# Start-up of a fused latent-attention and FFN kernel: a semaphore for each attention weight, folding that begins with batch 0's activations, constant rows by GpSimd's DMAs, early k stacks by ScalarE's DMAs

## The chip, the cores and the metric

One core of one Trainium2 chip runs the whole program. The metric is the device time of one execution in microseconds (us), as the median over runs.

## The reference

x is 16 batches of 256 tokens by 256 channels, with 16 heads of width 16 and a latent width of 64.

```python
k_eff = (Wdq.T @ Wuq.T @ Wuk)          # folded: Wuk^T (Wuq Wdq) maps x's latent to the keys
v_eff = (Wuv.T @ Wo.T)                 # folded
c_kv = x @ Wdkv.T
scores = (q @ k_eff) @ c_kv.T / sqrt(16), causal, softmax
x = layernorm(x + attention(x))
x = layernorm(x + gelu(x @ mxfp4(up) + up_bias) @ mxfp4(down) + down_bias)
```

The up and down weights (256 x 1024 and 1024 x 256) are quantised to MXFP4 in blocks of 32 inside the kernel.

## The kernel before

**Two blocks.** The first block does attention and the quantising; the second does the FFN over eight units of 512 rows. The change touches only the first.

**The steady order.** Attention is a hand-written pipeline over batches. Each engine runs `step(i, s)` for s from -2 (SyncE and GpSimd from -3) to 16, with a loop for the middle, and each step has twelve places `u` = 0 to 11. In step s an engine works on five batches at once: `old` (s-1), `now` (s), `nxt` (s+1), `far` (s+2) and `farther` (s+3). Every engine runs its list in order and waits on counting semaphores.

- `farther`: at u = 5 TensorE transposes x (`x_transposes`), ScalarE copies it out (`save_xT`); at u = 7 TensorE does the `down_projection` (it waits on `xT_saved`) and ScalarE saves its high part (`save_cc`); at u = 8 VectorE takes the low part (`cc_low_part`), and SyncE stacks the two with two DMAs (lines 295 and 297), on which the projections wait (`cc_stacked`).
- `far`: at u = 0 and 2 TensorE projects q and k. Each is split into three bf16 parts: ScalarE makes the high part (`hi_part`, line 588, at u = 0 and 2), VectorE the rest (`rest_part`, line 782), ScalarE the middle part (`mid_part`, line 593, at u = 3 for q and u = 4 for k), GpSimd the low part (line 694). SyncE copies the parts into the stacks `q_stk` and `k_stk`, 12 DMAs of 128 KB a batch (line 288): three for q's high part, three for k's, then two and two, then one and one.
- `nxt`: the first scores are made (TensorE), and their maxima reduced by VectorE (`maxima`, line 754). `now`: the second scores with the maxima in them, then exponentials (ScalarE) and values (TensorE).

**Step -2** therefore holds the projections of batch 0 and the x transposes and down projection of batch 1. **Step -1** holds batch 0's first scores, the projections of batch 1 and the down projection of batch 2. On TensorE the first score group of a step stands ahead of that step's projection of q, and the down projection at u = 7 stands ahead of score groups 8 to 11.

**The prologue** stands ahead of the steps. SyncE issues all loads (lines 245 to 256): seven attention weights and vectors and batch 0's x, batch 1's x, then the two FFN matrices of 1 MB each and a broadcast bias. All seven count on one semaphore, `w_loaded`. TensorE waits for all of them and for VectorE's three doubling copies (line 899), makes all fold transposes, then batch 0's x transposes, the first fold product (into bank 3), batch 0's down projection, and two more fold products. VectorE copies each result out (line 903) and makes the low parts of the folded weights (line 917 for q's). ScalarE ends its prologue with `fill_rows`: three DMAs that fill three constant rows of each k stack (line 534). GpSimd only makes constants.

Of the kernel before, what the change touches and what calls it, by code (L numbers as in the profile page):

```python
# [28 lines left out]
P = 128  # L29
# [16 lines left out]
def mk_layer(nc, x, Wdq, Wuq, Wdkv, Wuk, Wuv, Wo, up_w, up_b, dn_w, dn_b, out):  # L46
# [35 lines left out]
    with ExitStack() as top:  # L82
# [3 lines left out]
        def sem(name):  # L86
            return top.enter_context(nc.semaphore(name))
# [12 lines left out]
        wq_dn = w_q[:, CC * F:].rearrange("p (f c) -> p f c", c=C)  # L100


        w_loaded = sem("w_loaded")
        ffn_loaded = sem("ffn_loaded")
        const_made = sem("const_made")
        rows_set = sem("rows_set")
# [65 lines left out]
        with ExitStack() as pa:  # L172
# [67 lines left out]
            with nc.Block() as block:  # L240

                @block.sync
                def _(sp):

                    sp.dma_start(wd[0:L, :], Wdq).then_inc(w_loaded, 16)
                    sp.dma_start(wd[L:2 * L, :], Wdkv).then_inc(w_loaded, 16)
                    sp.dma_start(wuq2[:, :, 0:L], Wuq.rearrange("(c p) l -> p c l", p=P)).then_inc(w_loaded, 16)
                    sp.dma_start(x_in[0][:], x_v[:, 0:TB, :]).then_inc(x_loaded[0], 16)
                    sp.dma_start(wuk2[:, :, 0:L], Wuk.rearrange("(c p) l -> p c l", p=P)).then_inc(w_loaded, 16)
                    sp.dma_start(wuv2[:, :, 0:L], Wuv.rearrange("(c p) l -> p c l", p=P)).then_inc(w_loaded, 16)  # L250
                    sp.dma_start(wo, Wo.rearrange("(c p) m -> p c m", p=P)).then_inc(w_loaded, 16)
                    sp.dma_start(up_b_rows[:], up_b.rearrange("(f p) -> f p", p=P)).then_inc(w_loaded, 16)
                    sp.dma_start(x_in[1][:], x_v[:, TB:2 * TB, :]).then_inc(x_loaded[1], 16)
                    sp.dma_start(w_raw[:, 0:CC * F], up_w.rearrange("(c p) f -> p c f", p=P)).then_inc(ffn_loaded, 16)
                    sp.dma_start(w_raw[:, CC * F:], dn_w.rearrange("(f p) c -> p f c", p=P)).then_inc(ffn_loaded, 16)
                    sp.dma_start(dn_bias[:], dn_b.partition_broadcast(P)).then_inc(ffn_loaded, 16)

                    def live(i, c):
                        return i is not None or 0 <= c < NB

                    def step(i, s):

                        if live(i, s + 3) and not (i is None and s + 3 < 2):
                            b = Batch(i, s + 3)
                            if b.after(3):
                                sp.wait_ge(xT_ready, b.n - 2)
                            sp.dma_start(x_in[b.m][:], x_v[:, bass.ds(b.n * TB, TB), :]).then_inc(x_loaded[b.m], 16)

                        if live(i, s):
                            b = Batch(i, s)  # L270
                            if b.after(3):
                                sp.wait_ge(resid_done, (b.n - 2) * TB)
                            sp.dma_start(xr[b.m][:], x_v[:, bass.ds(b.n * TB, TB), :]).then_inc(xr_loaded[b.m], 16)

                            sp.wait_ge(nmT_saved, b.n + 1)
                            sp.dma_start(q_stk[b.m][MROW:ROWS, :, :], nmT[:, :]).then_inc(nmax_loaded[b.m], 16)

                        if live(i, s + 2):
                            b = Batch(i, s + 2)
                            if b.after(3):  # L280

                                sp.wait_ge(s2_ready, (b.n - 2) * U)
                            for part, (qs, ks) in enumerate(((q_hi, k_hi), (q_mid, k_mid), (q_lo, k_lo))):
                                for done, names, parts, stk in ((qs, Q_PARTS, qp, q_stk), (ks, K_PARTS, kp, k_stk)):
                                    sp.wait_ge(done, b.n + 1)
                                    for r in range(NPROD):
                                        if names[r] == part:
                                            sp.dma_start(
                                                stk[b.m][r:MROW:NPROD, :, :].rearrange("d (h c) t -> d h (c t)", c=CC),
                                                parts[part][:, :, :].rearrange("p c t -> p (c t)")).then_inc(stk_loaded[b.m], 16)  # L290

                        if live(i, s + 3):
                            b = Batch(i, s + 3)
                            sp.wait_ge(cc_rest, b.n + 1)
                            sp.dma_start(cc2[b.m][L:2 * L, 0, :].bitcast(F32),
                                         cc_low[0:L, :].bitcast(F32)).then_inc(cc_stacked[b.m], 16)
                            sp.dma_start(cc2[b.m][0:L, 1, :].bitcast(F32),
                                         cc_low[L:2 * L, :].bitcast(F32)).then_inc(cc_stacked[b.m], 16)

                    for s in range(-3, 4):  # L300
                        step(None, s)
                    with sp.Fori(0, 3) as i:
                        for s in range(4, 7):
                            step(i, s)
                    for s in range(13, 17):
                        step(None, s)

                @block.tensor
                def _(pe):
# [168 lines left out]
                                values(now, 1)  # L478


                    pe.wait_ge(const_made, 6)
                    pe.wait_ge(w_loaded, 7 * 16)

                    for c in range(CC):
                        nc.tensor.transpose(bank[0][:, c * P:(c + 1) * P], wd[:, c * P:(c + 1) * P], ident[:])
                    last = nc.tensor.transpose(bank[0][:, C:C + FC], up_b_rows[:], ident[0:FC, 0:FC])
                    last.then_inc(fold_ps, 1)
                    for c in range(CC):
                        last = nc.tensor.transpose(bank[1][:, c * P:(c + 1) * P], wuq2[:, c, :], ident[:])
                    last.then_inc(fold_ps, 1)  # L490
                    for j in range(CC):
                        for m in range(CC):
                            last = nc.tensor.transpose(bank[2][:, m * C + j * P:m * C + (j + 1) * P],
                                                       wo[:, j, m * P:(m + 1) * P], ident[:])
                    last.then_inc(fold_ps, 1)

                    x_transposes(Batch(None, 0))

                    pe.wait_ge(fold_sb, 2)
                    for m in range(CC):  # L500
                        last = mm(bank[3][:, m * C:(m + 1) * C], wuqT[0:L, m * P:(m + 1) * P], wd[0:L, :])
                    last.then_inc(fold_ps, 1)
                    down_projection(Batch(None, 0))

                    pe.wait_ge(fold_sb, 3)
                    for m in range(CC):
                        last = mm(bank[6][:, 0:C], wuv2[:, m, :], woT[:, m, :], start=m == 0, stop=m == CC - 1)
                    last.then_inc(fold_ps, 1)
# [17 lines left out]
                def _(act):  # L526
                    def live(i, c):
                        return i is not None or 0 <= c < NB

                    def fill_rows():  # L530

                        act.wait_ge(rows_set, ROWS_SET)
                        for t in range(3):
                            act.dma_start(k_stk[t][MROW:ROWS, :, :],
                                          ones_k[:].unsqueeze(1).to_broadcast([3, H, T])).then_inc(ones_set, 16)

                    def exponentials(b, u):
                        act.wait_ge(s2_ready, b.n * U + (u + 1))
# [65 lines left out]
                    def step(i, s):  # L604
# [6 lines left out]
                        for u in range(U):  # L611
# [13 lines left out]
                                save_v(nxt)  # L625
                            if u == 4 and has_far:
                                mid_part(far, k_r, k_rest, kp[1], k_mid)
                            if u == 5 and has_farther:
                                save_xT(farther)
                            if u == 6 and has_old:  # L630
# [24 lines left out]
                    for c in range(CC):  # L655
                        nc.scalar.activation(wk2[0][:, c], heads_inner(bank[7][:, 0:C])[:, c],
                                             ACT.Copy).then_inc(fold_high, 1)
                    fill_rows()

                    for s in range(-2, 4):  # L660
                        step(None, s)
# [7 lines left out]
                def _(pool):  # L669
# [15 lines left out]
                    for t in range(3):  # L685
                        pool.memset(v_sb[t][:, :, :, D:D + 1], 1.0).then_inc(rows_set, 1)
                        pool.memset(v_sb[t][:, :, :, D + 1:BLK], 0.0).then_inc(rows_set, 1)

                    def live(i, c):
                        return i is not None or 0 <= c < NB  # L690
# [49 lines left out]

                @block.vector
                def _(dve):
                    nc.vector.memset(nm_part[:], 0.0).then_inc(const_made, 1)

                    def live(i, c):
                        return i is not None or 0 <= c < NB
# [147 lines left out]
                            split_nmax(nxt, 3)  # L894
                            split_nmax(nxt, 4)

                    dve.wait_ge(w_loaded, 7 * 16)
                    for t in (wuq2, wuk2, wuv2):
                        nc.vector.tensor_copy(t[:, :, L:2 * L], t[:, :, 0:L]).then_inc(const_made, 1)

                    def copy(dst, src, n):
                        dve.wait_ge(fold_ps, n)
# [4 lines left out]
                        return t.rearrange("p (c h d) -> p c d h", c=CC, h=HC)  # L907

                    copy(wdT[:], bank[0][:, 0:C].rearrange("p (c l) -> p c l", c=CC), 1)
                    nc.vector.tensor_copy(up_bias[:], bank[0][:, C:C + FC])  # L910
                    copy(wuqT, bank[1][:, 0:C], 2)
                    copy(woT, bank[2][:, :].rearrange("p (c j) -> p c j", c=CC), 3)
                    copy(foldT, bank[3][:, :].rearrange("p (c j) -> p c j", c=CC), 4)

                    dve.wait_ge(fold_high, 2)
# [365 lines left out]
```

## Time and profile before

| | us |
|---|---|
| median of 3 runs | 470.05 (466.49 to 470.09) |
| the profiled execution | 468.87 |
| its span | 466.9 |
| TensorE busy | 416.6 (89%) |
| VectorE busy | 357.3 (77%) |
| ScalarE busy | 297.4 (64%) |
| GpSimd busy | 160.5 (34%) |
| DMA engines, share of the span | 32.3% for SyncE's queue |

The span runs from the first to the last instruction; 1.97 us of the profiled execution's time lie around it. Busy time is an average over parts with different limits, so the prologue (up to about 19 us) and steps -2 and -1 (to about 45 us) are read by themselves. The first block ends near 314 us. In a timeline a row is: start, duration, engine, line, what is written from what, count, and in brackets how long the engine had been idle and what released it. Engines with a q (SPq, ACTq) are their sequencers issuing DMAs.

### The profile page before, as it was taken

How to read it: one execution, taken by the hardware profiler on the slowest of the kernel's cores; microseconds unless marked ns; L12 is line 12 of the kernel's file. 1: busy time of each engine (PE TensorE's matmuls, PEld its weight loads, DVE VectorE, ACT ScalarE, POOL GpSimd, SP SyncE). 2: the span in 40 equal slices, each digit the busy share in tenths (PEclk: the TensorE clock that was granted, in tenths of full speed). 3: DMA queues.
4: the chain of work that ended last, by engine and by line, in shares of the span. 5: the costliest groups of instructions: out<-in, count | busy, mean ns of one | idle time of the engine just before them, and what ended most of it. 6: DMA issues, size and time to landing. Idle time of an engine off the chain costs nothing. (4 is left out here: it accounts for less than half of the span.)

```text
span 466.9 us, 12179 instructions
## 1 busy us (share of the span) xinstructions
PE 416.6 (89%) x4149; PEld 323.2 (69%) x4149; DVE 357.3 (77%) x888; ACT 297.4 (64%) x535; POOL 160.5 (34%) x299
## 2 busy tenths in 40 slices
PE   2658899999999999999999989767999999999980
PEld 2436677777777777777777766436899888788870
DVE  1327888899889889888888988577566886786776
ACT  1313686787786677768768666645777667667650
POOL 4011332432433333233243341234006347347451
PEclk9957999999999999999999999996999999999995
DMA  6356544544554553454464351000000100110112
GB/s 192 124 157 192 140 118 137 155 135 106 153 153 118 159 137 112 138 148 118 123 165 128 83 148 26 4 2 0 2 0 1 45 18 32 45 45 0 45 46 91
DMA packets 46863, 43.64 MB, mean 93 GB/s; under 512 B 5201, under 2 KB 46569, under 8 KB 46825
## 3 DMA queue, kind: packets, MB, share of 16 engines
q1 hardware_dynamic: 46672, 43.08, 32.3%
q8 instruction: 22, 0.36, 0.3%
q10 hardware_dynamic: 153, 0.07, 0.1%
q14 instruction: 16, 0.13, 0.1%
HBM read 11.21 MB, written 4.19 MB: 33 GB/s over the span
## 5 line engine op out<-in xcount | busy, mean ns | idle before, releaser
L754 DVE TENSOR_REDUCE nmax<-bank 128x4 f32<-128x512 f32 x192 | 130.6, 687 | 36.2 <-PE bank L311 35.2
L545 ACT ACTIVATE p<-bank 128x512 f32<-128x512 f32 x192 | 112.9, 595 | 57.0 <-PE bank L311 53.9
L311 PE MATMUL bank<-k_stk,q_stk 96*128 96x128 bf16 x768 | 76.7, 223 | 1.2 <-DVE nmax L754 1.2
L311 PEld LDWEIGHTS bank<-k_stk,q_stk 96*128 96x128 bf16 x768 | 55.6, 99 | 29.1 <-issue 9.9
L311 PE MATMUL bank<-q_stk,k_stk 99*128 99x128 bf16 x768 | 73.9, 218 | 0.5 <-ACT p L545 0.5
L1076 ACT ACTIVATE h_f<-bank,up_bias 128x512 f32<-128x512 f32 x64 | 44.0, 688 | 38.6 <-PE bank L1039 37.4
L1187 DVE TENSOR_TENSOR h_lo<-h_f,h_hi 128x512 fp32r<-128x512 f32 x64 | 53.0, 836 | 20.2 <-ACT h_hi L1084 20.1
L311 PEld LDWEIGHTS bank<-q_stk,k_stk 99*128 99x128 bf16 x768 | 56.5, 97 | 16.1 <-ACT p L545 0.7
L1049 PE MATMUL bank<-w_q,h_hi 128*128 128x256 f32 x256 | 66.0, 292 | 1.1 <-DVE h_lo L1187 0.9
L1049 PE MATMUL bank<-w_q,h_lo 128*128 128x256 f32 x256 | 63.9, 280 | 0.0
L311 PE MATMUL bank<-mask_qk,ident_bf 128*128 128x512 bf16 x128 | 50.3, 393 | 8.3 <-DMA k_stk<-k_part 7.2
L311 PE MATMUL bank<-p,v_sb 128*32 128x256 f32 (+1 forms) x1024 | 54.8, 332 | 0.0
L1039 PE MATMUL bank<-x1T_hi,w_q 128*128 128x512 f32 x128 | 51.7, 404 | 1.5 <-DVE x1T_lo L1182 1.5
L1049 PEld LDWEIGHTS bank<-w_q,h_hi 128*128 128x128 f32 x256 | 48.1, 188 | 6.9 <-DVE h_lo L1187 3.6
L311 PE MATMUL bank<-mask_kq,ident_bf 128*128 128x512 bf16 x128 | 49.0, 382 | 4.0 <-DMA q_stk<-nmT 2.6
L1039 PE MATMUL bank<-x1T_lo,w_q 128*128 128x512 f32 x128 | 51.6, 403 | 0.0
L694 POOL TENSOR_TENSOR q_part<-q_r,q_part 128x512 bf16<-128x512 f32 x16 | 18.6, 1161 | 91.9 <-ACT q_part L593 91.9
L1049 PEld LDWEIGHTS bank<-w_q,h_lo 128*128 128x128 f32 x256 | 48.2, 188 | 1.9
L1084 ACT ACTIVATE h_hi<-h_f 128x512 fp32r<-128x512 f32 x64 | 40.5, 632 | 2.0
L700 POOL TENSOR_TENSOR resid<-yn,xr 128x256 f32 (+1 forms) x32 | 23.2, 728 | 48.0 <-DVE yn L807 48.0
L311 PEld LDWEIGHTS bank<-p,v_sb 128*32 128x32 f32 x1024 | 26.7, 109 | 17.7 <-ACT p L545 0.2
L710 POOL TENSOR_TENSOR qt_y<-qt_y,qt_m 128x256 f32<-128x256 f32 x16 | 11.6, 727 | 55.3 <-DVE qt_y L853 55.3
(142 smaller groups left out, 693.8 us busy)
## 6 DMA issues: line engine op xcount, KB each, us to landing
q_stk<-q_part SPq DMA_DIRECT2D x96, 128.0 KB, 2.4
k_stk<-k_part SPq DMA_DIRECT2D x96, 128.0 KB, 2.4
x_in<-in_L_attn_x_dram SPq DMA_DIRECT2D x16, 256.0 KB, 2.9
xr<-in_L_attn_x_dram SPq DMA_DIRECT2D x16, 256.0 KB, 2.9
out_dram<-y SPq DMA_DIRECT2D x8, 512.0 KB, 2.9
cc<-cc_low SPq DMA_DIRECT2D x32, 64.0 KB, 2.0
w_raw<-in_L_ffn_up_kernel_dram SPq DMA_DIRECT2D x1, 1024.0 KB, 7.9
w_raw<-n_L_ffn_down_kernel_dram SPq DMA_DIRECT2D x1, 1024.0 KB, 8.4
```

Source lines behind the costliest of these rows:

```text
L311: return nc.tensor.matmul(o, lhsT, rhs, start=start, stop=stop, **kw)
L545: nc.scalar.activation(dst, PS2[u % 2][:, :].rearrange("p (h q) -> p h q", h=G), ACT.Exp, scale=SCALE).then_inc(exp_done, 1)
L694: pool.tensor_tensor(part[:, :, :], rest[:, :, :], mid[:, :, :], ALU.subtract).then_inc(done, 1)
L700: pool.tensor_tensor(resid[:, bass.ds(b.n * TB + t, 1), :], yn[:, t:t + 1, :], xr[b.m][:, t:t + 1, :], ALU.add).then_inc(resid_done, 1)
L710: ins = pool.tensor_tensor(qt_y[:], qt_y[:], qt_m[:], ALU.subtract)
L754: nc.vector.tensor_reduce(nmax[:, u % 3, h0:h0 + G], PS1[u % 2][:, :].rearrange("p (h k) -> p h k", h=G), axis=AX_X, op=ALU.max, negate=Tr ...
L1039: last = nc.tensor.matmul(UP[f % 2][:, :], wq_up[:, c, f * P:(f + 1) * P], part[b.m][:, c, :], start=k == 0, stop=k == 3)
L1049: last = nc.tensor.matmul(DN[t][:, 0:C], part[f % 4][:, t * P:(t + 1) * P], wq_dn[:, f, :], start=f == 0 and part is h_hi, stop=f == FC - ...
L1076: nc.scalar.activation(h_f[f % 4][:], UP[f % 2][:, :], ACT.Gelu_apprx_tanh, bias=up_bias[:, f:f + 1]).then_inc(h_done, 1)
L1084: nc.scalar.activation(h_hi[f % 4][:], h_f[f % 4][:], ACT.Copy).then_inc(h_hi_done, 1)
L1187: nc.vector.tensor_tensor(h_lo[f % 4][:], h_f[f % 4][:], h_hi[f % 4][:].bitcast(F32), ALU.subtract).then_inc(h_lo_done, 1)
```

## The change

- The one semaphore `w_loaded` becomes six: one for the two down weights, one each for Wuq, Wuk, Wuv, Wo and the FFN's up bias. The doubling copies get a semaphore of their own, `doubled`.
- SyncE's order of loads: batch 0's x goes ahead of Wuq, and Wo ahead of Wuk and Wuv.
- TensorE begins with the two transposes of the down weights and batch 0's x transposes, then Wuq's, then batch 0's down projection; then come the transposes of Wo and of the up bias, and the three fold products in the old order. VectorE's list is reordered to match; its low part of batch 0's latent still stands behind the copy of the first fold product and q's low weights.
- `fill_rows` leaves ScalarE. GpSimd issues those three DMAs once it has made its constants.
- For batches 0 and 1 (steps -2 and -1) the five DMAs of k's high and middle parts move from SyncE to ScalarE, behind `mid_part` of k at u = 4, which is ahead of `save_xT` at u = 5.

```diff
-        w_loaded = sem("w_loaded")
+        wd_loaded, wuq_loaded, wuk_loaded, wuv_loaded, wo_loaded, up_b_loaded = (...)
+        doubled = sem("doubled")
...
                     sp.dma_start(wd[L:2 * L, :], Wdkv).then_inc(wd_loaded, 16)
-                    sp.dma_start(wuq2[:, :, 0:L], ...).then_inc(w_loaded, 16)
                     sp.dma_start(x_in[0][:], x_v[:, 0:TB, :]).then_inc(x_loaded[0], 16)
+                    sp.dma_start(wuq2[:, :, 0:L], ...).then_inc(wuq_loaded, 16)
+                    sp.dma_start(wo, ...).then_inc(wo_loaded, 16)
...
                                 for done, names, parts, stk in ((qs, Q_PARTS, qp, q_stk), (ks, K_PARTS, kp, k_stk)):
+                                    if stk is k_stk and part < 2 and i is None and s < 0:
+                                        continue
...
-                    pe.wait_ge(const_made, 6)
-                    pe.wait_ge(w_loaded, 7 * 16)
+                    pe.wait_ge(const_made, 2)
+                    pe.wait_ge(wd_loaded, 2 * 16)
                     for c in range(CC):
+                        last = nc.tensor.transpose(bank[0][...], wd[...], ident[:])
                     last.then_inc(fold_ps, 1)
+                    x_transposes(Batch(None, 0))
+                    pe.wait_ge(doubled, 1)
                     for c in range(CC):
                         last = nc.tensor.transpose(bank[1][...], wuq2[:, c, :], ident[:])
                     last.then_inc(fold_ps, 1)
+                    pe.wait_ge(fold_sb, 1)
+                    down_projection(Batch(None, 0))
+                    pe.wait_ge(wo_loaded, 16)
...
-                    x_transposes(Batch(None, 0))
                     pe.wait_ge(fold_sb, 2)
                     for m in range(CC):
                         last = mm(bank[3][...], wuqT[...], wd[0:L, :])
                     last.then_inc(fold_ps, 1)
-                    down_projection(Batch(None, 0))
                     pe.wait_ge(fold_sb, 3)
+                    pe.wait_ge(doubled, 3)
...
-                    def fill_rows():
-                        act.wait_ge(rows_set, ROWS_SET)
-                        for t in range(3):
-                            act.dma_start(k_stk[t][MROW:ROWS, :, :], ...).then_inc(ones_set, 16)
+                    def stack_k(b):
+                        for part, done in enumerate((k_hi, k_mid)):
+                            act.wait_ge(done, b.n + 1)
+                            for r in range(NPROD):
+                                if K_PARTS[r] == part:
+                                    act.dma_start(k_stk[b.m][r:MROW:NPROD, :, :]..., kp[part]...)
...
                                 mid_part(far, k_r, k_rest, kp[1], k_mid)
+                                if i is None and s < 0:
+                                    stack_k(far)
...
-                    fill_rows()
...
+                    pool.wait_ge(rows_set, ROWS_SET)
+                    for t in range(3):
+                        pool.dma_start(k_stk[t][MROW:ROWS, :, :], ...).then_inc(ones_set, 16)
...
                     copy(wdT[:], bank[0][:, 0:C]..., 1)
+                    double(wuq2, wuq_loaded)
+                    copy(wuqT, bank[1][:, 0:C], 2)
+                    double(wuk2, wuk_loaded)
+                    double(wuv2, wuv_loaded)
+                    copy(woT, bank[2][:, :]..., 3)
                     nc.vector.tensor_copy(up_bias[:], bank[0][:, C:C + FC])
-                    copy(wuqT, bank[1][:, 0:C], 2)
-                    copy(woT, bank[2][:, :]..., 3)
                     copy(foldT, bank[3][:, :]..., 4)
```

## Rows read from the trace of the kernel before

**Rows 1.** The page: the span, and the issues of x with us to landing.

```profile
span 466.9 us, 12179 instructions
...
x_in<-in_L_attn_x_dram SPq DMA_DIRECT2D x16, 256.0 KB, 2.9
```

**Rows 2.** Stretches: busy us of each engine, then PEclk, DMA share, GB/s.

```profile
23.50:26.30 2.80, 2.07 (x4) 1.17 (x4) 0.00 (x0) 0.64 (x2) 1.53 (x2) 0.50 0.75 208
...
41.00:44.00 3.00, 1.13 (x11) 0.65 (x11) 2.82 (x7) 0.07 (x1) 0.00 (x0) 0.94 0.60 165
...
76.00:300.00 224.00, 216.88 (x2712) 158.79 (x2704) 195.15 (x511) 162.88 (x314) 74.34 (x92) 1.00 0.44 123
```

**Rows 3.** The timeline of the prologue, 0 to 20 us.

```profile
2.67 0.47 SPq L248 DMA_DIRECT2D x_in<-in_L_attn_x_dram  x1
...
7.71 0.50 DVE L899 COPY p<-p 128x128 f32<-128x128 f32 x3 [6.70 <-DMA up_b_rows<-in_L_ffn_up_bias_dram]
...
10.42 1.06 PE L371 MATMUL bank<-ident,x_in 128*128 128x128 f32 x4
...
11.40 2.07 PE L311 MATMUL bank<-p 64*128 64x256 f32 x4
...
13.41 2.07 PE L311 MATMUL bank<-xT,wdT 128*128 128x256 f32 x4
13.52 0.69 DVE L903 COPY p<-bank 128x512 f32<-128x512 f32 x1 [2.16 <-PE bank L311]
14.12 0.48 DVE L917 TENSOR_TENSOR wq_part<-bank,wq_part 128x128 fp32r<-128x128 f32 x2
...
16.15 0.42 DVE L790 TENSOR_TENSOR cc_low<-bank,cc 128x256 fp32r<-128x256 f32 x1 [1.54 <-ACT cc L573]
...
19.33 0.71 PE L311 MATMUL bank<-cc,wq_part 128*128 128x256 f32 x4 [1.63 <-DMA cc<-cc_low]
```

**Rows 4.** DMA busy tenths, 13 to 17 us in 40 slices of 0.1 us.

```profile
DMA  9999999886665444344343231211110000000000
```

**Rows 5.** The timeline: ScalarE's constant-row DMAs and the work behind them.

```profile
17.75 1.36 ACTq L534 DMA_DIRECT2D k_stk<-ones_k  x1
...
19.15 1.50 ACTq L534 DMA_DIRECT2D k_stk<-ones_k  x2
...
20.70 0.60 ACT L588 ACTIVATE q_part<-bank 128x512 bf16<-128x512 f32 x1 [2.51 <-PE bank L311]
```

**Rows 6.** The timeline of step -2, with one triple of stack DMAs.

```profile
21.32 1.94 SPq L288 DMA_DIRECT2D q_stk<-q_part  x3
...
22.65 0.63 ACT L593 ACTIVATE k_part<-k_r 128x512 bf16<-128x512 f32 x1
...
23.49 0.60 ACT L565 ACTIVATE xT<-bank 128x512 f32<-128x512 f32 x1 [0.21 <-PE bank L371]
...
24.14 2.07 PE L311 MATMUL bank<-xT,wdT 128*128 128x256 f32 x4 [0.69 <-ACT xT L565]
...
26.88 0.42 DVE L790 TENSOR_TENSOR cc_low<-bank,cc 128x256 fp32r<-128x256 f32 x1 [4.26 <-ACT cc L573]
...
29.14 0.60 SPq L295 DMA_DIRECT2D cc<-cc_low  x1
...
31.85 1.22 PE L311 MATMUL bank<-cc,wq_part 128*128 128x256 f32 x4
```

**Rows 7.** The timeline of step -1, the same chain for batch 2.

```profile
37.84 0.62 ACT L593 ACTIVATE k_part<-k_r 128x512 bf16<-128x512 f32 x1
...
38.36 0.59 ACT L565 ACTIVATE xT<-bank 128x512 f32<-128x512 f32 x1
...
39.03 1.11 PE L311 MATMUL bank<-xT,wdT 128*128 128x256 f32 x4
...
41.22 0.41 DVE L790 TENSOR_TENSOR cc_low<-bank,cc 128x256 fp32r<-128x256 f32 x1
...
42.11 0.61 SPq L295 DMA_DIRECT2D cc<-cc_low  x1
```

More of the change, by code:

```diff
@@ L100, in mk_layer @@
         wq_dn = w_q[:, CC * F:].rearrange("p (f c) -> p f c", c=C)
-        w_loaded = sem("w_loaded")
+        wd_loaded, wuq_loaded, wuk_loaded, wuv_loaded, wo_loaded, up_b_loaded = (
+            sem(n) for n in ("wd_loaded", "wuq_loaded", "wuk_loaded", "wuv_loaded", "wo_loaded", "up_b_loaded"))
+        doubled = sem("doubled")
         ffn_loaded = sem("ffn_loaded")
@@ L243, in _ @@
                 def _(sp):
-                    sp.dma_start(wd[0:L, :], Wdq).then_inc(w_loaded, 16)
-                    sp.dma_start(wd[L:2 * L, :], Wdkv).then_inc(w_loaded, 16)
-                    sp.dma_start(wuq2[:, :, 0:L], Wuq.rearrange("(c p) l -> p c l", p=P)).then_inc(w_loaded, 16)
+                    sp.dma_start(wd[0:L, :], Wdq).then_inc(wd_loaded, 16)
+                    sp.dma_start(wd[L:2 * L, :], Wdkv).then_inc(wd_loaded, 16)
                     sp.dma_start(x_in[0][:], x_v[:, 0:TB, :]).then_inc(x_loaded[0], 16)
[L249 to L252, printed above, removed]
+                    sp.dma_start(wuq2[:, :, 0:L], Wuq.rearrange("(c p) l -> p c l", p=P)).then_inc(wuq_loaded, 16)
+                    sp.dma_start(wo, Wo.rearrange("(c p) m -> p c m", p=P)).then_inc(wo_loaded, 16)
+                    sp.dma_start(wuk2[:, :, 0:L], Wuk.rearrange("(c p) l -> p c l", p=P)).then_inc(wuk_loaded, 16)
+                    sp.dma_start(wuv2[:, :, 0:L], Wuv.rearrange("(c p) l -> p c l", p=P)).then_inc(wuv_loaded, 16)
+                    sp.dma_start(up_b_rows[:], up_b.rearrange("(f p) -> f p", p=P)).then_inc(up_b_loaded, 16)
                     sp.dma_start(x_in[1][:], x_v[:, TB:2 * TB, :]).then_inc(x_loaded[1], 16)
@@ L478, in step @@
                                 values(now, 1)
-                    pe.wait_ge(const_made, 6)
-                    pe.wait_ge(w_loaded, 7 * 16)
+                    pe.wait_ge(const_made, 2)
+                    pe.wait_ge(wd_loaded, 2 * 16)
                     for c in range(CC):
-                        nc.tensor.transpose(bank[0][:, c * P:(c + 1) * P], wd[:, c * P:(c + 1) * P], ident[:])
-                    last = nc.tensor.transpose(bank[0][:, C:C + FC], up_b_rows[:], ident[0:FC, 0:FC])
+                        last = nc.tensor.transpose(bank[0][:, c * P:(c + 1) * P], wd[:, c * P:(c + 1) * P], ident[:])
                     last.then_inc(fold_ps, 1)
+                    x_transposes(Batch(None, 0))
+                    pe.wait_ge(doubled, 1)
                     for c in range(CC):
@@ L490, in _ @@
                     last.then_inc(fold_ps, 1)
+                    pe.wait_ge(fold_sb, 1)
+                    down_projection(Batch(None, 0))
+                    pe.wait_ge(wo_loaded, 16)
                     for j in range(CC):
                         for m in range(CC):
-                            last = nc.tensor.transpose(bank[2][:, m * C + j * P:m * C + (j + 1) * P],
-                                                       wo[:, j, m * P:(m + 1) * P], ident[:])
+                            nc.tensor.transpose(bank[2][:, m * C + j * P:m * C + (j + 1) * P],
+                                                wo[:, j, m * P:(m + 1) * P], ident[:])
+                    pe.wait_ge(up_b_loaded, 16)
+                    last = nc.tensor.transpose(bank[0][:, C:C + FC], up_b_rows[:], ident[0:FC, 0:FC])
                     last.then_inc(fold_ps, 1)
-                    x_transposes(Batch(None, 0))
                     pe.wait_ge(fold_sb, 2)
@@ L528, in live @@
                         return i is not None or 0 <= c < NB
-                    def fill_rows():
-                        act.wait_ge(rows_set, ROWS_SET)
-                        for t in range(3):
-                            act.dma_start(k_stk[t][MROW:ROWS, :, :],
-                                          ones_k[:].unsqueeze(1).to_broadcast([3, H, T])).then_inc(ones_set, 16)
+                    def stack_k(b):
[3 more added lines that the diff above has]
+                                if K_PARTS[r] == part:
+                                    act.dma_start(
+                                        k_stk[b.m][r:MROW:NPROD, :, :].rearrange("d (h c) t -> d h (c t)", c=CC),
+                                        kp[part][:, :, :].rearrange("p c t -> p (c t)")).then_inc(stk_loaded[b.m], 16)
                     def exponentials(b, u):
@@ L687, in _ @@
                         pool.memset(v_sb[t][:, :, :, D + 1:BLK], 0.0).then_inc(rows_set, 1)
+                    pool.wait_ge(rows_set, ROWS_SET)
+                    for t in range(3):
+                        pool.dma_start(k_stk[t][MROW:ROWS, :, :],
+                                      ones_k[:].unsqueeze(1).to_broadcast([3, H, T])).then_inc(ones_set, 16)
                     def live(i, c):
@@ L742, in _ @@
                 def _(dve):
-                    nc.vector.memset(nm_part[:], 0.0).then_inc(const_made, 1)
+                    nc.vector.memset(nm_part[:], 0.0)
                     def live(i, c):
@@ L895, in step, with double @@
                             split_nmax(nxt, 4)
-                    dve.wait_ge(w_loaded, 7 * 16)
-                    for t in (wuq2, wuk2, wuv2):
-                        nc.vector.tensor_copy(t[:, :, L:2 * L], t[:, :, 0:L]).then_inc(const_made, 1)
+                    def double(t, loaded):
+                        dve.wait_ge(loaded, 16)
+                        nc.vector.tensor_copy(t[:, :, L:2 * L], t[:, :, 0:L]).then_inc(doubled, 1)
                     def copy(dst, src, n):
@@ L909, in _ @@
                     copy(wdT[:], bank[0][:, 0:C].rearrange("p (c l) -> p c l", c=CC), 1)
+                    double(wuq2, wuq_loaded)
+                    copy(wuqT, bank[1][:, 0:C], 2)
+                    double(wuk2, wuk_loaded)
+                    double(wuv2, wuv_loaded)
+                    copy(woT, bank[2][:, :].rearrange("p (c j) -> p c j", c=CC), 3)
                     nc.vector.tensor_copy(up_bias[:], bank[0][:, C:C + FC])
-                    copy(wuqT, bank[1][:, 0:C], 2)
-                    copy(woT, bank[2][:, :].rearrange("p (c j) -> p c j", c=CC), 3)
                     copy(foldT, bank[3][:, :].rearrange("p (c j) -> p c j", c=CC), 4)
```

## The prediction, as written before the run

> **What bounds the kernel now.** I read the page first, for the span of 466.9 us [rows 1]. Then I cut the span into stretches. From 76 to 300 us TensorE is busy 216.88 of 224 us at a full clock [rows 2]: the steady part is a TensorE queue with next to no holes, none of its lines is edited, and it takes as long whenever it starts. So the change is worth what it moves the moment at which step 0 begins on TensorE, near 45 us. All that follows inherits that shift, and nothing later can give it back or add to it. The rest of the argument is about the first 45 us, read in the timeline.
>
> The prologue is a chain with one late start. VectorE is idle for 6.70 us, until the last of the small loads has landed at 7.71 us, and TensorE stands behind it. Then the chain runs through transposes, the first fold product (2.07 us), batch 0's down projection (13.41 to 15.48 us), the low part of the latent (16.15 to 16.57 us) and its two stacking DMAs, and TensorE starts batch 0's q projection at 19.33 us [rows 3]. After that comes step -2: high and middle parts, batch 1's down projection, stacking, q projection of batch 1 at 31.85 us [rows 6]. Step -1 repeats this for batch 2 [rows 7] and ends where step 0 begins.
>
> **Part 1: separate semaphores and the new order (a gain).** I walk the new list with the old durations. x is issued one place earlier, about 0.6 us before 2.67 us [rows 3], and takes 2.9 us to land [rows 1]: 4.95 us. TensorE has by then done the down weights' transposes. Four x transposes take 1.06 us [rows 3]: 6.0. Wuq's two, at half of that, plus handovers: 6.8. The copy of x by ScalarE (0.60 us [rows 6]) lies beside them. Down projection 2.07 us [rows 3]: 8.9. Five more transposes, Wo's and the bias's, 1.3 us: 10.2. First fold product 2.07 us: 12.3. Now the catch: VectorE's low part of the latent, which needs only the down projection of 8.9 us, is queued behind the copy of that fold product (0.69) and q's low weights (0.48) [rows 3]: 13.05, 13.6, and the low part itself ends at 14.05 us instead of 16.57. That is 2.5 us gained. The other two fold products and their low parts end about 1 us before the stacking has landed, so they stay hidden. The clock may be up sooner, which could give 0.7 us more; if the loads of x or Wuq land 1 us later it gives 1 us less.
>
> One thing can eat it. The two stacking DMAs would be issued from 14.1 us, and the DMA engines are still at nine tenths at 13.5 us and not clear before 16.0 us, with the FFN matrices and the broadcast bias [rows 4]. Before, the stacking was issued when they were clear. The old distance, from the low part's end at 16.57 us to the projection at 19.33 us [rows 3], is 2.76; behind 14.05 us it gives 16.8 us, just behind that tail. So I charge nothing, with a bound of all 2.5 us if the queue holds them up throughout. In the Trainium skill, the page DMA: Bandwidth & Descriptors, section Queues, rings and completion order, has it that a DMA engine takes the descriptors of a ring in the order in which they were put there. By that rule the stacking, on the same queue as the FFN loads, could not begin on an engine before that engine's tail has gone; if it begins only at 16.0 us it lands a little past 17 us, and the sum is some 0.3 us higher. Rows 4 show the tail but no small transfer behind it.
>
> **Part 2: constant rows by GpSimd (a small gain).** ScalarE spends 2.90 us on three issues, from 17.75 to 20.65 us, and its high part of q starts at 20.70 us, though TensorE's projection was through by 19.33 + 0.71 = 20.04 us [rows 5, 3]. So 0.65 us go. Their new cost lies in GpSimd's idle time: it has nothing to do from about 6 us until the low part of q. No row shows a DMA of GpSimd. The rows it fills are not read before the first second-score group, well beyond 25 us, so even 5 us an issue would be hidden.
>
> **Part 3: k stacks by ScalarE (a loss).** SyncE's row has three issues in 1.94 us, 0.65 each [rows 6], and five of them leave SyncE in each of steps -2 and -1. ScalarE's own issues show 0.75 each for the two later ones and 1.36 for the first, 0.97 on average [rows 5]. The form is SyncE's, so I take 0.65 and keep 0.97 for the range. Rows 5 also show that the first issue was begun at 17.75 us while ScalarE had an activation still to run (the row behind it starts when issues end). I therefore let k's three high-part DMAs overlap the middle part: ScalarE is taken from the start of that activation for 5 x 0.65 = 3.25 us. Were there no overlap, it would be 0.6 us more a step.
>
> In step -2 the copy of batch 1's x then starts 3.25 us behind 22.65, at 25.9 instead of 23.49 (old scale) [rows 6]: 2.4 us late. TensorE's down projection waits for it, and behind that the low part and the stacking. But the stacking of batch 1 had been waiting itself: its low part was ready at 27.30 us and SyncE, busy with the stacks, issued it only at 29.14 us [rows 6]. That 1.8 us of queue is gone with the five DMAs. Net loss 0.6 us at batch 1's q projection. Batch 0's first scores, which the faster stacks release, come up some 3 us sooner, but the down projection stands ahead of them on TensorE and the q projection of batch 1 right behind them, so this brings nothing.
>
> In step -1 batch 2's copy starts at 37.84 + 3.25 = 41.1 us instead of 38.36 [rows 7]: 2.75 us late. TensorE's score groups 8 to 11 stand behind the down projection, so VectorE's last maxima and the low part behind them move by the same 2.75. SyncE's queue gives back only 42.11 - 41.63 = 0.45 [rows 7]. Net loss 2.3 us at step 0.
>
> The transfers themselves get closer together: from 23.5 to 26.3 us the stack DMAs hold the engines at 0.75 and 208 GB/s [rows 2], and twelve of 128 KB in about half their old time would want more than the whole. They would land some 1 us later than their issues suggest, still ahead of the down projection that stands in front of their reader, so no term for it.
>
> **The clock.** The extra wait leaves TensorE with nothing for about 2.8 us in the middle of step -1. After a lean stretch of like length, 41 to 44 us with 1.13 of 3 us busy, the granted clock starts to fall (0.94), and a down projection takes 2.07 us at the 1.2 GHz level (0.50) against 1.11 us at 2.4 GHz [rows 2, 6, 7]. If the clock falls there too, it costs 1.0 us there and perhaps 0.5 behind. I take 0.6.
>
> **The sum.** -2.5 - 0.65 + 0.6 + 2.3 + 0.6 = +0.35 us. On the profiled execution's 468.87 us (span 466.9 and 1.97 around it) that is 469.2; on the median of 470.05, which lies 1.2 above, it is 470.4. I say 469.8.
>
> **The rivals.**
> - *ScalarE's issues do not hold up its later work.* For it: each issue only occupies the sequencer, and activations ran beside the first one. Against it: the high part of q began 0.05 us after the last issue ended. Then the losses of part 3 vanish and SyncE's queue time comes back: -2.5 - 0.65 - 1.8 - 0.45 = -5.4, some 464 us.
> - *Slower: ScalarE's issues are dearer than SyncE's.* At 0.97 us each the five take 4.85 instead of 3.25, which is 1.6 more in each step; without the overlap 0.6 more in each; if SyncE and ScalarE also slow each other while both issue, more. Two times 2.2 on top of +0.35 gives +4.75, 474 to 475 us. It passes 1% (4.7 us) from a pitch of about 1 us without overlap. For it: the only ScalarE rows are the dear ones. Against it: those two later ones are at 0.75.
> - *The new prologue order gains nothing*, because the stacking DMAs sit behind the FFN loads or because the weights land late. The sum is +2.85, some 472.5 us. Against it: the tail is clear at 16.0 us, and the fold chain would still be early.
>
> **How the numbers follow.** Forecast 0.70, issues that hold nothing up 0.10, dear issues 0.10, no gain in the prologue 0.10. The measurement tells about 1%, 4.7 us, from no change. Faster by over 1% comes only from the first rival: 0.10, and 0.01 of the forecast's tail. Slower by over 1% comes from the second and a little of the third: 0.11. Within: 0.78. The range takes the third rival in and most of the others: low is the forecast less 0.7 for the clock, 0.6 for a flat clock in step -1, 1.0 for issues at 0.5 us and a spread like that of the three runs (2 us), 465.5; high is 474.
>
> **What would show it.** Right: the q projection of batch 0 starts near 16.8 us and the high part of q within 0.1 us of its end; five ScalarE issues in line with k's middle part, with the copy of x right behind; TensorE idle before batch 2's down projection on ScalarE's copy, some 3 us; batch 1's q projection near 29.3 us and batch 2's near 45. Wrong: a first low part that ends much before or after 14 us, a stacking that lands past 18 us, issues far from 0.65 us, a steady part of another length than before, or a shift at step 0 that the end of the first block does not keep.

## The result, and the profile after

| | before | after |
|---|---|---|
| median of 20 runs | 467.81 us (464.27 to 470.13) | 471.61 us (469.48 to 473.49) |
| span of the profiled execution | 466.9 us | 469.5 us |
| ratio of the times | | 1.0089 (95%: 1.0064 to 1.0114) |

The change makes the kernel 0.9% slower. My forecast was no change that can be told, 469.8 us and a shift of +0.35 us. The measured 471.6 us is inside the range of 465.5 to 474, but the shift is 3.8 us, and its interval (3.0 to 5.3 us) excludes no change.

The timelines below are of the changed kernel. First the prologue, which answers to [rows 3]:

```profile
6.04 1.99 POOL L705 DMA_DIRECT2D k_stk<-ones_k  x3 [0.31 <-POOL v_sb L701]
...
6.92 2.04 PE L315 MATMUL bank<-xT,wdT 128*128 128x256 f32 x4 [0.35 <-ACT xT L578]
...
9.72 0.48 PE L315 MATMUL bank<-p 64*128 64x256 f32 x1
...
10.89 0.69 DVE L923 COPY p<-bank 128x512 f32<-128x512 f32 x1 [0.29 <-PE bank L315]
...
11.89 0.41 DVE L809 TENSOR_TENSOR cc_low<-bank,cc 128x256 fp32r<-128x256 f32 x1
...
12.88 0.60 SPq L301 DMA_DIRECT2D cc<-cc_low  x1
...
18.14 1.19 PE L315 MATMUL bank<-cc,wq_part 128*128 128x256 f32 x4 [5.36 <-DMA cc<-cc_low]
```

The new list does what it says: the low part of batch 0's latent ends at 12.30 us, 4.3 us sooner than the 16.57 of before. But TensorE then waits for the two stacking DMAs until 18.14 us. From low part to projection it was 2.76 us before; now it is 5.84. Three quarters of the gain are lost there.

Steps -2 and -1, which answer to [rows 6, 7]:

```profile
19.36 0.60 ACT L601 ACTIVATE q_part<-bank 128x512 bf16<-128x512 f32 x1 [6.11 <-PE bank L315]
...
21.58 3.40 ACTq L546 DMA_DIRECT2D k_stk<-k_part  x5
...
25.08 0.60 ACT L578 ACTIVATE xT<-bank 128x512 f32<-128x512 f32 x1 [2.88 <-issue]
...
25.73 2.08 PE L315 MATMUL bank<-xT,wdT 128*128 128x256 f32 x4 [2.96 <-ACT xT L578]
...
31.54 1.22 PE L315 MATMUL bank<-cc,wq_part 128*128 128x256 f32 x4 [1.25 <-DMA cc<-cc_low]
...
37.87 4.04 ACTq L546 DMA_DIRECT2D k_stk<-k_part  x4
...
42.02 0.60 ACT L578 ACTIVATE xT<-bank 128x512 f32<-128x512 f32 x1 [3.81 <-issue]
...
42.66 1.34 PE L315 MATMUL bank<-xT,wdT 128*128 128x256 f32 x4 [3.79 <-ACT xT L578]
...
45.51 0.41 DVE L809 TENSOR_TENSOR cc_low<-bank,cc 128x256 fp32r<-128x256 f32 x1
...
48.56 1.22 PE L315 MATMUL bank<-cc,wq_part 128*128 128x256 f32 x4
```

The words to read are "3.81 <-issue" and "3.79 <-ACT xT". ScalarE is idle because its sequencer is issuing; the copy of x stands behind the issues; and TensorE stands behind the copy. The rows of step -1 before had neither wait.

The start of each batch's q projection on TensorE makes a ruler. The next table is worked out from these starts in each timeline (19.33, 31.85, 44.83, 60.27, 77.89 us before and 262.87 for batch 15; 18.14, 31.54, 48.56, 63.96, 80.60 and 265.92 after).

| us | prologue (to batch 0) | step -2 | step -1 | batch 2 starts | step 0 | step 1 | batch 4 to 15 |
|---|---|---|---|---|---|---|---|
| before | 19.33 | 12.52 | 12.98 | 44.83 | 15.44 | 17.62 | 184.98 |
| after | 18.14 | 13.40 | 17.02 | 48.56 | 15.40 | 16.64 | 185.32 |

So the prologue gives 1.2 us, step -2 takes 0.9 and step -1 takes 4.0: +3.7 us at batch 2. The two spans differ by only 2.6 us, because step 1 is 1 us longer in this profile of before (17.62 us; 16.6 to 17.1 us in most of the runs below). The medians differ by 3.8. The profiled execution of before was 1.1 us slower than its median, that of after 0.3 faster, which would account for the gap; whether step 1 is longer in every execution of before is not shown.

### The profile page after: what moved, and what is told of

Its sections match the earlier page's. It is cut to its first block and busy times, and to the rows that moved or that the text cites. A ratio compares the mean times of both kernels' runs of the same rounds, so it can differ in the third digit from the quotient of the medians.

```text
span 469.5 us, 12181 instructions
## 1 busy us (share of the span) xinstructions
PE 419.7 (89%) x4149; PEld 324.3 (69%) x4149; DVE 357.2 (76%) x888; ACT 298.1 (63%) x535; POOL 162.9 (35%) x302
```

## The experiments

All ratios are to the kernel before on the same chip. The same ruler is read in each profile; the time from batch 4's (the end of step 1) to batch 15's q projection stays within 184.7 and 185.6 us in all of them.

**1. k stacks back on SyncE.** The rest of the change stays.

```diff
-                                    if stk is k_stk and part < 2 and i is None and s < 0:
-                                        continue
...
-                                if i is None and s < 0:
-                                    stack_k(far)
```

> The changed kernel with k's high and middle stack DMAs back on SyncE; the new prologue and GpSimd's constant rows stay. Theory (the loss sits in ScalarE's issues ahead of the copy of x): q projection of batch 0 at 18.1 us as changed, then steps -2 and -1 as long as before (12.5 and 13.0 us), so batch 2's q projection near 43.6 us and a time 1 us below the kernel before, ratio 0.997. Rival (the lower clock or GpSimd's DMAs in the prologue cause the loss): it stays within 1 us of the changed kernel, ratio 1.008.

Measured: 466.66 us, ratio 0.996 (0.9931 to 0.9988). Prologue 18.52, step -2 12.40, step -1 13.25 us. Taking ScalarE's issues away turns the change from slower into slightly faster, so the loss is in them.

**2. k stacks alone.** The kernel before, with the moved stack DMAs and nothing else (the edit above the other way round).

> The kernel before with the stack DMAs of k moved to ScalarE, and nothing else of the change. Theory: the loss of steps -2 and -1 in full without the prologue's gain, +4 to +5.5 us over before, ratio 1.009 to 1.012. Rival of my prediction's step: +2.9 us, ratio 1.006. Rival (the new prologue is to blame): ratio 1.000.

Measured: 472.93 us, ratio 1.0095 (1.006 to 1.0129). Prologue 19.43, step -2 13.98, step -1 16.41 us: the moved issues cost 1.5 and 3.4 us without any of the new prologue. My priced 2.9 us, a ratio of 1.006, is the interval's lower edge.

**3. ScalarE's issues behind the latent's high part.**

```diff
                                 mid_part(far, k_r, k_rest, kp[1], k_mid)
-                                if i is None and s < 0:
-                                    stack_k(far)
...
                                 save_cc(farther)
+                                if has_far and i is None and s < 0:
+                                    stack_k(far)
```

> The changed kernel with ScalarE's five stack issues moved from u = 4, ahead of the copy of x, to u = 7, behind the copy of the latent's high part. Theory (the place in ScalarE's list costs, not the issuing): the down projections start within 0.3 us of x's transposes, ratio to before 0.990 to 1.000. Rival (that ScalarE issues DMAs at all is the cost, by contention with SyncE's issues and transfers): ratio 1.005 or more.

Measured: 470.55 us, ratio 1.0038 (1.001 to 1.0066). I missed. The down projections start at once, as theory had it, but the stacks are now issued from 25.94 us on, and the first scores of batch 0, which stand ahead of the q projection on TensorE, wait for them. From the timeline of this run:

```profile
25.94 3.28 ACTq L546 DMA_DIRECT2D k_stk<-k_part  x5
...
32.53 0.58 PE L315 MATMUL bank<-mask_qk,ident_bf 128*128 128x512 bf16 x1 [6.63 <-DMA k_stk<-k_part]
```

Step -2 takes 14.80 us and step -1 15.60. So neither place tried in ScalarE's list is good: ahead of the copy of x the issues hold up the down projection, behind the latent's high part they hold up the scores. In step -1 the five issues took 3.19 us here, 0.64 each, SyncE issuing beside them, so an issue of ScalarE is not dear in itself.

**4. ScalarE's stacks for batch 0 only.**

```diff
-                                if i is None and s < 0:
+                                if i is None and s == -2:
                                     stack_k(far)
```

> The changed kernel with ScalarE's k stacks for batch 0 alone; batch 1's go back to SyncE. Theory (the loss is made mostly in step -1, by the wait in front of batch 2's down projection with the one long issue and the lower clock that follow): batch 0's to batch 1's q projection as in the changed kernel, 13.4 us, batch 1's to batch 2's back to 13.0 to 13.3 instead of 17.0, ratio 0.998 to 1.000. Rival (both steps lose alike, 2.4 us each as in my prediction's walk): ratio 1.003 to 1.005.

Measured: 467.57 us, ratio 0.9981 (0.9956 to 1.0007). Prologue 18.47, step -2 13.52, step -1 13.18 us. Step -1's loss is gone with its own five issues; step -2 keeps its 1.1 us over run 1. Most of the loss in steps -2 and -1 is step -1's.

**5. GpSimd's constant rows alone, on the kernel before.**

```diff
-                    fill_rows()
...
+                    pool.wait_ge(rows_set, ROWS_SET)
+                    for t in range(3):
+                        pool.dma_start(k_stk[t][MROW:ROWS, :, :], ...).then_inc(ones_set, 16)
```

> The kernel before with only the constant rows moved to GpSimd's DMAs. Prediction's step: high part of q of batch 0 0.65 us sooner, ratio 0.9985. Rival (GpSimd's DMAs slow the FFN loads that run beside them): DMA rate under 250 GB/s somewhere between 8 and 14 us where it was above 350, tail of the FFN loads past 16.5 us and the stacking DMAs of batch 0 landing later than 19.2 us, ratio 1.000 to 1.002.

Measured: 467.32 us, ratio 0.9969 (0.9945 to 0.9994). The high part of q starts at 20.09 us for 20.70, as priced, and batch 2's q projection at 44.15 for 44.83. The forecast ratio of 0.9985 lies in the interval. Both expectations hold in part: the FFN loads are slowed too (246 GB/s between 9 and 13 us where it was 344), but in the old prologue the stacking is issued late enough (17.19 us) to land as before.

**6. The new prologue alone.** Constant rows and k stacks as before.

> The new semaphores, load order and prologue lists alone: constant rows stay ScalarE's last prologue work, k stacks stay SyncE's. Theory (GpSimd's DMAs slow the FFN loads and so push their tail onto batch 0's stacking): without them the tail is clear by 16 us, the q projection of batch 0 starts at 16.2 to 16.8 us, ScalarE's issues lie in its idle time from 13.5 us, ratio 0.992 to 0.994. Rival (the tail of the FFN loads alone holds the stacking up, GpSimd's DMAs do nothing): q projection at 18.0 us or later, ratio 0.996.

Measured: 464.83 us, ratio 0.9939 (0.9907 to 0.9971). q projection of batch 0 at 16.61 us. What released it was no longer the stacking but the end of the fold chain:

```profile
16.61 0.74 PE L313 MATMUL bank<-cc,wq_part 128*128 128x256 f32 x4 [1.06 <-DVE wk_part L950]
```

**7. The changed kernel with the constant rows back on ScalarE.**

> The changed kernel with only the constant rows back at the end of ScalarE's prologue. Same two theories as for the prologue alone: q projection of batch 0 at 16.2 to 16.8 us and 1.5 us less than the changed kernel, ratio 1.004 to 1.006, or q projection at 18.1 us and the changed kernel's time, ratio 1.008 to 1.010.

Measured: 469.12 us, ratio 1.0023 (0.9992 to 1.0055), lower than either forecast. q projection of batch 0 at 16.20 us against 18.14. The DMA view from 9 to 13 us, first this run, then the changed kernel:

```profile
DMA packets 1001, 1.46 MB, mean 365 GB/s; under 512 B 17, under 2 KB 854, under 8 KB 1001
...
q1 hardware_dynamic: 1001, 1.46, 102.0%
```

```profile
DMA packets 648, 1.00 MB, mean 251 GB/s; under 512 B 111, under 2 KB 501, under 8 KB 648
...
q1 hardware_dynamic: 539, 0.94, 95.9%
q0 software_dynamic: 109, 0.06, 9.8%
```

The DMA engines are as busy in both, but with 109 packets of GpSimd's queue in between, SyncE's queue moves 0.94 MB in these 4 us instead of 1.46. So with 0.06 MB of constants in between, half a megabyte less of FFN loads moves in these 4 us, and their tail and the stacking behind it come later. Runs 6 and 7 differ from their partners (1 and the changed kernel) only in who fills the rows, and start batch 0's q projection 1.9 us sooner each. With the engine the moment changes too: GpSimd issues these DMAs from 6.04 us on, ScalarE in run 7 from 12.58 us on, when most of the loads are through. Whether it is GpSimd's queue or the earlier moment that slows the loads, no run separates.

**8. The FFN down matrix out of the prologue.** Run 1 with this 1 MB and the bias loaded at the end of step 0; ScalarE's wait for them moves to step 3 (left out of the lines below).

```diff
-                    sp.dma_start(w_raw[:, CC * F:], dn_w...).then_inc(ffn_loaded, 16)
-                    sp.dma_start(dn_bias[:], dn_b.partition_broadcast(P)).then_inc(ffn_loaded, 16)
...
+                        if i is None and s == 0:
+                            sp.dma_start(w_raw[:, CC * F:], dn_w...).then_inc(ffn_loaded, 16)
+                            sp.dma_start(dn_bias[:], dn_b.partition_broadcast(P)).then_inc(ffn_loaded, 16)
```

> The run with SyncE's k stacks (new prologue, GpSimd's constant rows) with the FFN down matrix and its bias loaded at the end of step 0 instead of in the prologue. Theory (batch 0's stacking, issued at 12.7 us, waits behind the FFN loads of its own queue): it lands 2 to 3 us after its issue, q projection of batch 0 at 15.2 to 16.0 us against 18.5, so some 2.5 to 3 us less than that run, ratio 0.989 to 0.991. Rival (GpSimd's DMAs hold it by themselves): q projection at 17.5 us or later, ratio 0.995.

Measured: 464.75 us, ratio 0.9932 (0.9901 to 0.9964). Batch 0's stacking is issued at 12.66 and 13.22 us and read at once:

```profile
13.22 0.60 SPq L298 DMA_DIRECT2D cc<-cc_low  x1
...
15.38 0.71 PE L315 MATMUL bank<-cc,wq_part 128*128 128x256 f32 x4 [2.27 <-DMA cc<-cc_low]
```

From second issue to projection it is 2.2 us, in the changed kernel 5.3. GpSimd's DMAs are still there, so they alone do not hold the stacking up: it is the FFN tail, which they lengthen. The gain over run 1 in time is half of what I expected; step 1 takes 18.74 us, 2 us more than in the changed kernel.

**9. The down matrix right behind batch 0's stacking**, in the hole of the DMA engines (`s == -3` for `s == 0` in the edit above, and ScalarE's wait back at step 0).

> The run with SyncE's k stacks and the new prologue, with the FFN down matrix and its bias loaded right behind batch 0's stacking, in the hole of the DMA engines from 13 to 17 us, instead of at the end of step 0. Theory (the late place cost some 2 us in a later step, 18.7 us for 17): q projection of batch 0 at 15.4 us, batch 0's k stacks up to 1 us late and hidden, all later steps of 17 us or less, ratio 0.987 to 0.990. Rival (the load delays the stacks in step -2): ratio 0.993.

Measured: 463.96 us, ratio 0.9904 (0.987 to 0.9937). Prologue 15.92, step -2 12.38, step -1 14.19, step 1 16.64 us. Step 1 is whole again. Step -1 gives some of it back; in it one issue of SyncE takes 2.18 us.

**10. k's middle part issued by GpSimd, on run 8.** GpSimd has nothing else queued behind its low parts in these two steps. The two DMAs get a semaphore of their own, on which their readers wait (left out of the lines below).

```diff
                             lo_part(far, k_r, kp[1], k_mid, kp[2], k_lo)
+                            if i is None and s < 0:
+                                for r in range(NPROD):
+                                    if K_PARTS[r] == 1:
+                                        pool.dma_start(k_stk[far.m][r:MROW:NPROD, :, :]..., kp[1]...)
```

> The run with the late down matrix, and the two DMAs of k's middle part of batches 0 and 1 issued by GpSimd behind its two low parts instead of by SyncE. Theory (an engine with nothing behind the issues can take them at no cost): step -2 shortens by 1.3 us, step -1 by up to 0.5, ratio 0.985 to 0.988. Rival (a DMA of GpSimd lands so late that the first scores wait for it): step -2 as long as in that run or longer, ratio 0.990 or more.

Measured: 464.07 us, ratio 0.9919 (0.9886 to 0.9952); step -2 11.58 and step -1 12.22 us, against 11.89 and 13.75 in run 8. I had forecast 0.985 to 0.988 and missed. The profile shows the two steps shorter by 1.8 us together; the ratios' intervals overlap, so in the times this is not settled.

**11. The same on run 9.**

> The same with the two DMAs of k's middle part of batches 0 and 1 issued by GpSimd behind its low parts. Theory: another 1 to 2 us, ratio 0.983 to 0.988, the best of all. Rival (steps -2 and -1 end on the stacks' landing): ratio as without it.

Measured: 463.14 us, ratio 0.9888 (0.9856 to 0.992), the lowest ratio of all; batch 2's q projection at 41.05 us. It can't be told from run 9 by its time, so the further 1 to 2 us that I forecast are not shown.

## Why the prediction was wrong

**The frame held from batch 4 on, not for step 1.** The steady part takes the same time from wherever it starts, and the changed kernel's shift at batch 2 (3.7 us) agrees with the one of the medians (3.8). But I wrote that nothing later can give the shift back, and step 1 took between 16.6 and 18.7 us in these profiles: it gave 1 us back between the profiles of before and after, and took 2 in run 8.

**Part 1, the walk of the prologue, was sound; the step "So I charge nothing" failed.** The low part ended at 12.30 us for my 14.05. About half of this is the first fold product: begun at 9.72 us, it was copied out from 10.89, 1.2 us for the 2.07 I had priced. The granted clock reads 1.00 in these rows before and after alike, so it does not tell the two apart, and why the product was shorter stays open. It varies between runs: the same lists of TensorE and VectorE ended the low part at 12.06 us in run 7 and at 13.63 in run 6. But I had taken the old 2.76 us from low part to projection, and it was 5.84. The Trainium skill's rule that I set beside it, in DMA: Bandwidth & Descriptors, section Queues, rings and completion order, that each DMA engine takes a ring's descriptors in order, would have the stacking begin behind the FFN loads on SyncE's queue. The trace agrees: SyncE's queue stayed busy until 17.45 us and the projection started at 18.14, and run 8, with one of the two matrices out of the way, started it 3.1 us sooner than run 1. Of the 4.3 us by which the low part came sooner 3.1 were lost behind it: the gain was 1.2 us for my 2.5.

**Part 2, the constant rows: the 0.65 us were right, the cover was not.** Run 5 shows the 0.61 us. I asked only whether GpSimd had time and whether the rows were due. I never asked what their transfers do to others on the same 16 DMA engines: 1.9 us at batch 0's q projection in the new prologue (runs 6 and 7). In the changed kernel the 0.65 us also shrink to some 0.15, because batch 0's q projection takes 1.19 us for 0.71. TensorE had waited 5.36 us for the stacking, and the granted clock had fallen to 0.50, the 1.2 GHz level:

```profile
17.00:18.00 1.00, 0.00 (x0) 0.00 (x0) 0.00 (x0) 0.00 (x0) 0.00 (x0) 0.50 0.06 21
```

**Part 3, the five issues: right in kind, too small in size.** In step -2 ScalarE was taken for 3.40 us from the start of the middle part (21.58 to 24.98) for my 3.25, overlap included. From the end of q's high part to batch 1's q projection it took 11.58 us for 10.55 before, +1.0 for my +0.6. In step -1 the term was mis-sized. I had the copy of batch 2's x 2.75 us late; measured from batch 1's q projection it came 10.48 us after instead of 6.51, which is 3.97 late. The middle part began where it had (6.04 us behind the q projection for 5.99), so the lateness is that of the issues, and one of them makes the difference:

```profile
37.27 0.57 ACTq L546 DMA_DIRECT2D k_stk<-k_part  x1
...
37.87 0.62 ACTq L546 DMA_DIRECT2D k_stk<-k_part  x1
...
38.52 2.08 ACTq L546 DMA_DIRECT2D k_stk<-k_part  x1
```

Four of the five take about 0.6 us and one takes 2.08, 1.4 us above its price. Runs 2 and 7 have a long one in the same place (1.49 and 1.59 us), and their copy of x is 3.4 and 3.5 us late. The trace of before had a long issue at this place too, but SyncE's queue bore it:

```profile
39.81 0.96 SPq L288 DMA_DIRECT2D k_stk<-k_part  x1
```

**The clock.** I took 0.6 us for it. The granted clock fell in the wait that the change makes, and stayed at its lower level:

```profile
40.00:42.00 2.00, 0.00 (x0) 0.00 (x0) 0.00 (x0) 0.00 (x0) 0.00 (x0) 1.00 0.56 148
42.00:44.00 2.00, 1.33 (x5) 0.94 (x6) 0.00 (x0) 0.60 (x1) 0.00 (x0) 0.86 0.49 133
44.00:46.00 2.00, 2.00 (x15) 1.29 (x12) 1.10 (x3) 0.90 (x2) 0.00 (x0) 0.50 0.00 0
```

After TensorE's nothing from 40 to 42 us come 0.86 and then 0.50, the 1.2 GHz level. The low part of batch 2's latent is then 4.6 us late (14.38 us behind batch 1's q projection for 9.78), 0.6 more than the copy of x. That is my size. Run 7 bears the clock out in part: there the down projection took 2.08 us instead of 1.34, and the low part was 1.4 us later than the copy of x. That the clock makes all of the 0.6 is my reading, not shown by a run. With SyncE's 0.5 us of slack given back, about 4.0 are left, as step -1 shows.

**The rivals.** "ScalarE's issues do not hold up its later work" is refuted by "3.81 <-issue". "ScalarE's issues are dearer" had the right place and the wrong reason: their usual price is SyncE's, and one is long. "The new prologue order gains nothing" named the right queue: half of the forecast gain went there, not all. The forecast of no change fell because two terms erred in one direction: the prologue fell 1.3 us short of its gain, and steps -2 and -1 were priced about 2 us too cheap, 0.9 and 1.1.

## What to carry to other kernels

A DMA issue is work in its engine's in-order list. Do not put it ahead of that engine's critical copy; look for an engine with nothing behind it (GpSimd behind its last part of a step shortened the two steps in the profile of run 10, though the times do not settle it). Before shortening a chain that ends in a small transfer, look at what bulk loads stand on that transfer's queue at its new time, and issue the bulk behind it. Ask of a "hidden" DMA not only who waits for it but whose transfers it shares the engines with.

## What I had not expected of the hardware

- With three small DMAs of GpSimd (24 KB each, 512 B rows) among SyncE's bulk loads, the DMA engines moved 251 to 275 GB/s from 9 to 13 us (the changed kernel and run 1), and 365 to 371 without them (runs 7 and 6), shown busy throughout in all four.
- In each of the thirteen profiles one instruction-queue packet of 0.02 MB moves, between 33 and 41 us. In twelve of them the issue of a stack DMA takes 0.89 to 2.18 us for the usual 0.6 and begins within about 1 us of it, on ScalarE or SyncE, whichever is issuing. In run 3 the packet moves between 40 and 41 us, while neither of the two issues, and no issue near it is long. That the fetch of code causes the long issue was not tested.
